# First experts phase, tail: normalisation of the new rows and the lowest query part go from VectorE to GpSimd

## What was changed

GpSimd normalises a chunk with two operations over four tiles at once, a subtraction and a multiplication, with mean and inverse deviation broadcast along the row; on DVE it was one operation for each tile with both scalars. GpSimd also makes the lowest part of the queries. DVE's other operations keep their order. ScalarE's, TensorE's and SyncE's programs are the same.

```diff
+                def normalise(n):
+
+                    rows = slice(n * TPC, (n + 1) * TPC)
+                    pool.wait_ge(inverse_again, n + 1)
+                    nc.gpsimd.tensor_tensor(x_in[:, rows], x_new[:, rows], moments[:, rows, 0:1].broadcast_to([P, TPC, P]), ALU.subtract).then_inc(centred, 1)
+                    pool.wait_ge(centred, n + 1)
+                    nc.gpsimd.tensor_tensor(x_in[:, rows], x_in[:, rows], inverse[:, rows, None].broadcast_to([P, TPC, P]), ALU.mult).then_inc(normed_again, 1)
+
+                def lowest_part(m):
+                    pool.wait_ge(mid_made, m + 1)
+                    nc.gpsimd.tensor_tensor(part[:, m % 2, 2], rest[:, m % 2], part[:, m % 2, 1], ALU.subtract).then_inc(low_made, 1)
+
+                if q_stack is not None:
+                    for n in range(NC + 1):
+                        if n < NC:
+                            normalise(n)
+                        if n:
+                            lowest_part(n - 1)
...
                     nc.vector.reciprocal(inverse[:, rows.start:rows.stop], deviation[:, rows.start:rows.stop]).then_inc(inverse_again, 1)
-                    dve.wait_ge(inverse_again, n + 1)
-
-                    for j in rows:
-                        last = nc.vector.tensor_scalar(x_in[:, j], x_new[:, j], moments[:, j, 0:1], inverse[:, j:j + 1], ALU.subtract, ALU.mult)
-                    last.then_inc(normed_again, 1)
...
                             nc.vector.tensor_tensor(rest[:, m % 2], scaled[:, m % 2], part[:, m % 2, 0], ALU.subtract).then_inc(rest_made, 1)
-                            dve.wait_ge(mid_made, m + 1)
-                            nc.vector.tensor_tensor(part[:, m % 2, 2], rest[:, m % 2], part[:, m % 2, 1], ALU.subtract).then_inc(low_made, 1)
```

More of the change, by code:

```diff
@@ L1800, in experts_phase @@
                 c.sem(n) for n in ("next_in", "sqrt_ready", "root_again", "stats_again", "moments_again", "inverse_again"))
-            normed_again, turned_again, x_t_again, q_made, scaled_made, high_made, rest_made, mid_made, low_made = (
-                c.sem(n) for n in ("normed_again", "turned_again", "x_t_again", "q_made", "scaled_made", "high_made", "rest_made",
+            centred, normed_again, turned_again, x_t_again, q_made, scaled_made, high_made, rest_made, mid_made, low_made = (
+                c.sem(n) for n in ("centred", "normed_again", "turned_again", "x_t_again", "q_made", "scaled_made", "high_made", "rest_made",
                                    "mid_made", "low_made"))
```

## What the kernel has to compute

```python
x = x + tanh(g_xattn[0]) * L0_attention(layernorm(x), ctx, side, mask)
x = x + tanh(g_ffn[0]) * L0_experts(layernorm(x))      # 8 experts, two for each row
x = x + tanh(g_xattn[1]) * L1_attention(layernorm(x), ctx, mask)
x = x + tanh(g_ffn[1]) * L1_experts(layernorm(x))      # 8 experts, one for each row

def layernorm(x):
    return (x - mean(x)) / sqrt(var(x) + 1e-5)
# the next attention's queries: layernorm(x) @ wq.T + bq
```

## Baseline

| what | value |
|---|---|
| median of three runs | 2916.56 us |
| profiled execution, its own time | 2925.22 us |
| span of that execution in the trace | 2922.8 us |
| mean granted TensorE clock | 0.924 |
| busy share PE, DVE, ACT, POOL | 86%, 77%, 69%, 54% |
| first sum of the tail (L2292) starts at | 2165.0 us |
| first of the second attention's set-up starts at | 2243.27 us |

### One profiled run, no edit

How to read it: one execution, slowest core, us unless ns; L and a number is a source line. 1 busy time by engine, 2 the same in 40 slices (tenths; PEclk the granted TensorE clock), 3 DMA queues, 4 the chain that set the end, 5 groups by cost and what they waited for, 6 DMA issues and landing times. The chain is left out here.

```text
span 2922.8 us, 78228 instructions
## 1 busy us (share of the span) xinstructions
PE 2525.2 (86%) x30119; PEld 1681.7 (58%) x30119; DVE 2250.3 (77%) x4695; ACT 2025.9 (69%) x2825; POOL 1585.9 (54%) x984
## 2 busy tenths in 40 slices
PE   6982499999999999999999999848853999999566
PEld 4651377777777777777777777637741233333255
DVE  4764599999899999999999999675665887885365
ACT  3552598989898989898989898617741466667221
POOL 3550577777777777777777777427731110110064
PEclk9995699999999999999999999959975799999678
DMA  5994543234423443334233432031144432220313
GB/s 185 311 299 118 122 86 84 72 75 87 85 67 77 87 84 74 74 85 88 73 73 83 88 74 50 7 93 53 52 113 112 78 63 62 55 54 13 95 39 93
DMA packets 268960, 261.94 MB, mean 90 GB/s; under 512 B 73657, under 2 KB 246297, under 8 KB 268569
## 3 DMA queue, kind: packets, MB, share of 16 engines
q1 hardware_dynamic: 256368, 229.66, 32.5%
q0 software_dynamic: 7168, 14.69, 1.8%
q10 hardware_dynamic: 5056, 12.61, 1.4%
HBM read 184.96 MB, written 71.33 MB: 88 GB/s over the span
## 5 line engine op out<-in xcount | busy, mean ns | idle before, releaser
L1114 POOL TENSOR_TENSOR attention_prob<-attention_prob,attention_side 128x1024 f32<-128x1024 f32 x512 | 1119.4, 2188 | 368.0 <-ACT attention_prob L1207 367.6
L1245 DVE CUSTOM_DVE_ANT_0 attention_prob<-attention_s_ps,attention_away 128x1602 f32<-128x1602 f32 x512 | 934.2, 1825 | 122.3 <-PE attention_s_ps L1157 111.6
L1207 ACT ACTIVATE attention_prob<-attention_prob,attention_lowest 128x1602 f32<-128x1602 f32 x512 | 836.9, 1634 | 140.5 <-DVE attention_lowest L1245 135.0
L1167 PE MATMUL attention_t_ps<-ident,attention_prob 128*128 128x128 f32 (+1 forms) x6656 | 868.6, 278 | 5.3 <-POOL attention_prob L1114 5.3
L1167 PEld LDWEIGHTS attention_t_ps<-ident,attention_prob 128*128 128x128 f32 (+1 forms) x6656 | 717.2, 141 | 203.3 <-issue 182.3
L1218 ACT COPY attention_turned_sb<-attention_t_ps 128x512 f32<-128x512 f32 x1024 | 543.3, 581 | 53.6 <-PE attention_t_ps L1167 40.7
L1260 DVE TENSOR_TENSOR attention_turned_sb<-attention_t_ps,attention_side_t 128x512 f32<-128x512 f32 (+1 forms) x640 | 438.4, 685 | 57.3 <-PE attention_t_ps L1167 57.1
L1181 PE MATMUL attention_o_ps<-attention_turned_sb,attention_values 128*8 128x128 f32 x13312 | 459.5, 273 | 0.0
L1181 PEld LDWEIGHTS attention_o_ps<-attention_turned_sb,attention_values 128*8 128x8 f32 x13312 | 311.5, 89 | 77.0 <-ACT attention_turned_sb L1218 37.1
L809 ACT ACTIVATE attention1late_prob<-attention1late_b_ps 128x1024 f32<-128x1024 f32 (+1 forms) x256 | 261.8, 1023 | 124.9 <-PE attention1late_b_ps L747 119.7
L846 DVE CUSTOM_DVE_ANT_0 attention1late_waste<-attention1late_a_ps,attention1late_away 128x449 bf16<-128x449 f32 x512 | 296.6, 623 | 62.6 <-PE attention1late_a_ps L716 58.7
(11 more groups left out here) (238 smaller groups left out, 2632.3 us busy)
## 6 DMA issues: line engine op xcount, KB each, us to landing
attention_mask<-in_mask SPq DMA_DIRECT2D x32, 800.5 KB, 5.7
k_stack<-context_part SPq DMA_DIRECT2D x48, 400.2 KB, 6.5
attention_side<-in_side SPq DMA_DIRECT2D x32, 512.0 KB, 4.1
v_rows<-context_v_stage SPq DMA_DIRECT2D x16, 832.0 KB, 5.8
attention_values<-v_rows SPq DMA_DIRECT2D x64, 208.0 KB, 3.6
attention_queries<-q_stack SPq DMA_DIRECT2D x64, 192.0 KB, 4.9
context_ctx_t<-in_ctx_t ACTq DMA_DIRECT2D x14, 800.5 KB, 7.5
attention_keys<-k_stack SPq DMA_DIRECT2D x64, 150.2 KB
```

The lines of the kernel that those rows point to most:

```text
L1114: nc.gpsimd.tensor_tensor(prob[:, n % NSLOT, 0:GT * P], prob[:, n % NSLOT, 0:GT * P], side[:, qt], ALU.mult).then_inc(weighted, 1)
L1167: last = nc.tensor.transpose(t_ps[0:m, bank, j * P:(j + 1) * P], prob[:, (step * HG + j) % NSLOT, kt * P:kt * P + m], ident[:])
L1207: nc.scalar.activation(prob[:, n % NSLOT], prob[:, n % NSLOT], ACT.Exp, bias=lowest[:, u:u + 1], scale=-1.0, accum_out=total[:, u:u + 1]). ...
L1245: nc.vector.tensor_tensor_reduce(prob[:, n % NSLOT].rearrange("p (a k) -> p a k", a=2), s_ps[:, :, 0:HALF], away[:, qt].rearrange("p (a k) ...
```

## Forecast, written ahead of the run

The loop through scaling, GpSimd's normalisation and projection was to bound the tail at 7.95 us a chunk: 5.0 us saved over seven periods, less 2.0 and about 0.6 us at the last chunk, net 2.4 us, giving 2914.2 us (2909.5 to 2918.5).

## Measured

The edit hardly moved the run time (-0.26%).

| | before | after |
|---|---|---|
| median of 22 runs each | 2918.48 us | 2911.53 us |
| ratio, 95% interval | | 0.9974 (0.9966 to 0.9982) |
| profiled execution, its own time | 2925.22 us | 2911.74 us |
| span of that execution in the trace | 2922.8 us | 2909.2 us |
| mean granted TensorE clock | 0.924 | 0.929 |

By the ratio, which is that of the means (2911.63 to 2919.30 us), the kernel became faster by 0.26%: 7.6 us of 2918.48, with an interval of 5.3 to 9.9 us. The medians lie 6.95 us apart.

What follows compares the result with a forecast made beforehand.

Steps and rivals of the forecast that it cites:

- What bounds the tail: First experts phase's tail: DVE's 1.74 us wait goes; the loop through scaling, normalisation and projection becomes longest, 4.85 us plus GpSimd's operations.
- The new step of 7.95 us: Tail, per 512-row chunk: 4.85 us plus 3.1 us for GpSimd's two operations, 0.7 us less than 8.67 us.
- The prediction's other case: Tail step if broadcasting cost GpSimd nothing: period 7.4 us, kernel time about 2909.5 us.
- Seven steps at the full gain: Tail of the first experts phase: 0.7 us less over each of seven periods, 5.0 us saved.
- The end of the tail 2.6 us later: Last chunk, ahead of the last query stores: normalisation 2.0 us longer, lowest part on GpSimd about 0.6 us longer.
- Net 2.4 us, within 0.2%: Whole kernel: 2.4 us saved after the last chunk's loss; a change within 0.2% was given a chance of 0.76.
- The 2914.2 us: Whole kernel: the predicted time after the change, with a range of 2909.5 to 2918.5 us.

## Review

### Why the prediction was right and wrong

The main cause: with the change DVE no longer makes the lowest part of the queries, and so no longer stands for 1.74 us in each step, in its in-order queue, until ScalarE has cast the middle part. With the lowest part alone on GpSimd the tail, from the first addition of the rows to the start of the next phase, went from 78.28 to 69.59 us and the kernel became 10.8 us faster. With the lowest part still on DVE but one step later, nothing taken off DVE, the tail went to 67.35 us and the kernel became 12.3 us faster. Moving the normalisation works against it: alone it made the kernel 9.3 us slower, and beside the lowest part it brought the tail from 69.59 back up to 73.44 us. What is left is 4.84 us of tail.

- What bounds the tail: right. The prediction said that a step of the tail (one chunk of 512 rows, 8.67 us) holds a wait of 1.74 us for the middle part, that this wait goes, and that the loop scaling, reciprocal, normalisation, turning and projection becomes the longest. In the trace after, DVE waits 0.32 us for the projection at each scaling; this loop outside GpSimd's two operations was put at 4.85 us and is 4.88 us (7.36 less 2.48).
- The new step of 7.95 us: wrong, and this is the term of the sum that was mis-sized. Each GpSimd operation was taken at 1.5 us, because one broadcasting operation of another phase takes 2.05 us for 576 elements. In the trace that row does not look like a price of broadcasting: it started while a DVE operation was running and ended 1.00 us behind it (the rows stand at the end). The two new operations took 1.04 and 1.37 us, together 2.48 us with the gap instead of 3.1 us. The step fell to 7.36 us, a gain of 1.31 us a step and not 0.7 us. The prediction's other case, a step of 7.4 us if broadcasting cost nothing, is what happened, with some luck in the size: it had 1.22 us for each operation, and one was faster and the other held up.
- Seven steps at the full gain: wrong. Six of them have it. Between the reciprocals of the first two chunks the kernel before needed only 6.02 us, as there is no earlier chunk whose middle part is waited for; the change made this step 1.10 us longer.
- The end of the tail 2.6 us later: right in its path, and too large. The last chunk's normalisation was put at 2.0 us longer and its lowest part at 0.6 us longer, ahead of the last stores. SyncE does wait for this lowest part before the last six stores. The normalisation took 1.41 us longer and the lowest part 0.46 us, and the end came 1.92 us later.
- Net 2.4 us, within 0.2%: wrong in its most probable case. The seven steps in the place of six and the first step left out partly cancel the first mistake, by luck, and the tail gave 4.84 us (0.17%); the kernel gave 7.6 us (0.26%, interval 0.18 to 0.34%), and the prediction had given a gain of over 0.2% a chance of 0.18. The time of 2911.53 us lies inside 2909.5 to 2918.5 us. The 2914.2 us were also counted from 2916.56 us, the median of three runs, where that of the 22 is 2918.48 us.
- Not foreseen: DVE and GpSimd hold each other up. It costs 0.33 us of each steady step in the multiplication that lies on the loop, about 2 us over six steps. On DVE it costs 1.17 us a step, which DVE's slack took up: it still arrived 0.32 us early.

Between the tail's 4.84 us and the 7.6 us (5.3 to 9.9) of the kernel stay 0.4 to 5 us. The two profiled executions differ outside the tail by 8.7 us in the gating of the second experts phase, where the granted clock was 0.62 in one and 0.84 in the other. Such differences also occur between runs of one kernel: 21 runs of the kernel before went from 2914.17 us at a mean clock of 0.929 to 2926.94 us at 0.924. Nor does this gating go with the length of the tail: from the first to the last start of its 64 gate matmuls were 31.8 us before, 23.1 us with the change, 27.3 us with the lowest part alone moved, 27.4 us with the normalisation alone moved and 23.2 us with the lowest part one step later, in one profile each. Whether the change makes that clock rise earlier on the average, or the 22 runs happened to fall so, was not tried and stays open.

### What to carry to other kernels

When an in-order queue stands idle for another engine in every step, first look whether the waiting operation can be done a step later in the same queue: here that brought more (tail 67.35 us) than moving that operation to an idle engine (69.59 us) or two operations (73.44 us). Moving an operation to a slower engine paid here for the operation that only a store waits for, and cost for the one that lies on the loop through the other engines. Before a row of another phase is taken as a price, look at what ran beside it. Count the steps at the steady pace from the trace, as the first step and the last stores have bounds of their own.

### What the runs showed of the hardware

A GpSimd operation with a broadcast operand over 4 x 128 elements took 1.04 us, the one with two full operands and a bf16 output 1.15 us, so no surcharge for the broadcast shows. The Trainium skill's page GPSIMD Engine Reference, section 3.1 Elementwise — side-by-side cycle accounting, has about 2.6 cycles for each element of a two-input operation, at 1.2 GHz an estimate of 1.11 us for 512 elements; the 1.15 us of the trace are near it.

In these traces DVE and GpSimd slow each other down only in certain pairs. The subtraction that makes the rest took 0.69 us with GpSimd at rest and 1.07 us beside GpSimd's subtraction; the four first additions of DVE 1.13 and 1.91 us, and 2.75 us in the first chunk, where both GpSimd operations fall into them; GpSimd's multiplication 1.04 and 1.37 us; with the lowest part alone on GpSimd, DVE's second addition 1.14 and 2.04 us. DVE's statistics, with one input, took 0.87 us in both cases, though GpSimd's 1.15 us fell into them. The Trainium skill, page SBUF — State Buffer, section SBUF: two separate sides, says that a DVE operation with two SBUF inputs and a GpSimd operation that reads SBUF exclude each other on one pair of ports for a whole instruction. These traces agree: the 2.04 us are 1.14 us and 0.90 us of a GpSimd operation of 1.19 us.

The same holding up fits the row of 2.05 us for 576 elements with a broadcast operand, in the gating of the first experts phase. These rows are from the timeline of the kernel before.

```profile
1941.14 0.76 DVE L2204 TENSOR_TENSOR experts_slot_is<-experts_count,experts_slot_no 128x576 bf16<-128x576 f32 x1
...
1944.58 1.21 DVE L2208 TENSOR_TENSOR experts_row_is<-experts_count,experts_row_no 128x1024 bf16<-128x1024 f32 x1
...
1944.73 2.06 POOL L1897 TENSOR_TENSOR experts_slot_has<-experts_slot_is,experts_tile_no 128x576 bf16<-128x576 bf16 x1 [0.69 <-DVE experts_slot_is L2204]
1945.71 1.70 DVE L2204 TENSOR_TENSOR experts_slot_is<-experts_count,experts_slot_no 128x576 bf16<-128x576 f32 x1
```

GpSimd's operation starts while DVE's of 1.21 us is running, and ends 1.00 us behind that one's end at 1945.79. DVE's next operation took 0.76 us with GpSimd at rest; here it takes 1.70 us and ends 0.62 us behind GpSimd's. So about half of the 2.06 us is a wait, and some 1.00 us is the operation itself. That is read from one timeline; no run gave GpSimd this operation with DVE at rest, so it stays a reading and is not shown by a change.
